# A four-layer graph network on one core: in the two single-head attentions every third step's capping and multiplying by edge counts is done by GpSimd

## The chip, the cores and the metric

The kernel runs on one core of a Trainium2 chip. The core has five instruction streams that run side by side and meet only at semaphores: TensorE (PE in the profile), the vector engine (DVE), the scalar engine (ACT), GpSimd (POOL), and SyncE (SP), which here only issues DMAs. The metric is the device time of one execution in microseconds (us), the median of several runs. Lower is better.

## The reference, cut to what matters

The program is one pass of four graph layers over 3125 nodes and 103125 edges. The change touches the last layer, which holds two graph attentions with a single head of 32 features each, one after the other:

```python
def _gat(h_in, src, dst, W, a_s, a_d, b):
    N = h_in.shape[0]
    h = h_in @ W
    e = jax.nn.leaky_relu((h @ a_s)[src] + (h @ a_d)[dst], 0.2)
    m = jax.ops.segment_max(e, dst, num_segments=N)
    ex = jnp.exp(e - m[dst])
    den = jax.ops.segment_sum(ex, dst, num_segments=N)
    alpha = ex / den[dst]
    out = jax.ops.segment_sum(alpha[:, None] * h[src], dst, num_segments=N)
    return out + b
...
h = jax.nn.relu(_gat(x, src, dst, W_g1, as_g1, ad_g1, b_g1))
h = jax.nn.relu(_gat(h, src, dst, W_g2, as_g2, ad_g2, b_g2))
```

The first layer has an attention of the same kind with four heads.

## The kernel before, in words

The edges are not walked one by one. Early in the program a matrix of counts is made in DRAM (`counts`): for each pair of source and destination node, how many edges join them. An attention is then dense. For a block of 125 source nodes (of 128 partitions) and a window of destination nodes it computes exp(score) for every pair, multiplies by the count, and lets TensorE sum over the source nodes. Pairs without an edge have count 0 and drop out.

The function `attention(n)` exists once for each engine; n = 0 is the four-head attention, n = 1 and n = 2 are the single-head ones. A single-head attention has two windows of 1563 and 1562 destination columns (`halves_d`), 25 source blocks each, so 50 steps. One step q is this chain:

1. DVE, `scores(q)`, line 2253: one `scalar_tensor_tensor` over 128 x 1563 float32. It reads two operands from SBUF and writes the slot `e1[q % 5]`. It increments `g_pre`.
2. ACT, line 1217: the exponential, in place in that slot. It increments `g_exp`.
3. DVE, `counted(q)`, line 2263: one `scalar_tensor_tensor`, min(e, 2.0) times the counts, in place. Both operands come from SBUF. It increments `g_mul`.
4. PE, line 1605: four matrix products of 391 columns (the last of 390 or 389), added up in four PSUM banks over the 25 blocks. The trace records each float32 product as two MATMUL rows, so a step has eight. It increments `g_mm`.

DVE's program order is scores(q), counted(q-2), scores(q+1), counted(q-1), and so on. `e1` has five slots (`RE=5`), so scores(q) first waits until `g_mm` says that the products of step q-5 are done. The counts come by DMA into a ring of four slots (`NCT=4`): SP, line 797, loads those of step q once step q-4 has been multiplied. SP takes its waits in the order of the steps.

GpSimd has no work in this part of the program. Its last work is the gather of edge features (line 986). Earlier it issues indirect DMAs for two scatters (lines 953 and 975), the second of which still runs while the four-head attention begins; each of these instructions reads a column of 128 indices out of SBUF. Elsewhere GpSimd has only memsets, iotas and affine selects of up to 480 columns.

The helper `settle` of the GpSimd program makes GpSimd wait for its own instruction before the next one.

## Time and profile before

| | |
|---|---|
| median of 3 runs | 6443.0 us (6439.95, 6443.0, 6450.62) |
| span of the profiled execution | 6438.6 us |
| DVE busy over the span | 4624.4 us, 72% |
| PE busy | 4806.3 us, 75% |
| GpSimd busy | 2881.2 us, 45%, none of it after 4767 us |
| first single-head attention | scores from 5865.2 us, last product done at 6042.7 us |
| second single-head attention | scores from 6185.1 us, last product done at 6362.6 us |

The span runs from the first to the last instruction of one execution under the hardware profiler. Its own device time beside the span isn't given; the three runs lie 1.4 to 12.0 us above the span, and the median 4.4 us. Busy shares are of the whole program. What the change is worth has to be read in the two stretches of some 177 us in which it acts.

### The profile page before, as it was taken

The numbers are of one execution on the slowest core, as the hardware profiler recorded it, in microseconds if no ns is written. First come the engines' busy times: TensorE is split into PE (matmuls) and PEld (weight loads), VectorE is DVE, ScalarE is ACT, GpSimd is POOL, SyncE is SP. The second block draws the span as 40 slices with busy tenths as digits, with TensorE's granted clock in tenths as the row PEclk, the third lists the DMA queues.
The fourth block names the chain that finished last, engine by engine and source line by source line (L and its number), as shares of the span: only waits on it lengthen the run. The fifth ranks groups of instructions, "written<-read, shape, count | busy, mean of one in ns | idle before, by whom it ended". The sixth has DMA issues, their size and how long they took to land.

```text
span 6438.6 us, 83860 instructions
## 1 busy us (share of the span) xinstructions
PE 4806.3 (75%) x23649; PEld 3414.6 (53%) x23649; DVE 4624.4 (72%) x5654; ACT 2192.1 (34%) x4386; POOL 2881.2 (45%) x3112
## 2 busy tenths in 40 slices
PE   7826999985888933477774777777778999974648
PEld 4415888874777823233332666666666555861213
DVE  9796776435877869899997888888885000159796
ACT  5623443333555334355552222222206000133223
POOL 0077777777777777740000777777740000000000
PEclk9999999997999955699996888878878999967777
DMA  9993444436888799832233666666641444126573
GB/s 245 280 225 89 139 139 139 137 125 220 293 288 285 244 339 332 274 116 70 72 74 99 219 215 221 217 216 218 219 112 48 144 154 152 40 73 218 176 227 127
DMA packets 695981, 1161.93 MB, mean 180 GB/s; under 512 B 268057, under 2 KB 483586, under 8 KB 681701
## 3 DMA queue, kind: packets, MB, share of 16 engines
q1 hardware_dynamic: 327403, 534.90, 28.6%
q0 software_dynamic: 134656, 328.87, 16.4%
q10 hardware_dynamic: 233594, 293.96, 13.1%
q8 instruction: 185, 3.03, 0.2%
q14 instruction: 143, 1.17, 0.1%
HBM read 672.47 MB, written 484.93 MB: 180 GB/s over the span
## 4 chain that ended last, share of the span: by engine, by line
DVE 30%; PE 29%; POOL 18%; issue 12%; DMA 6%; ACTq 2%; ACT 1%; SPq 1%; DVEq 0%; POOLq 0%
POOL slots_by_block_pair L953 13%; PE psall L1695 8%; PE psall L1544 8%; DVE arena L2253 6%; DVE arena L2263 6%; DVE arena L2224 6%; DMA arena<-table_x,arena 4%; PE psall L1628 4%; POOL arena L986 4%; DVE arena L2317 3%; DVE arena L2460 3%; ACTq L1132 2%; POOL idle L955 1%; PE psall L1402 1%; DMA arena<-counts 1%
## 5 line engine op out<-in xcount | busy, mean ns | idle before, releaser
L986 POOL DMA_INDIRECT arena<-table_x,arena x856 | 952.1, 1112 | 992.8 <-DMA arena<-slots_by_src 687.7
L953 POOL DMA_INDIRECT slots_by_block_pair<-arena x806 | 828.2, 1028 | 574.4 <-DVE arena L2009 315.1
L1605 PE MATMUL psall<-arena 128*65 128x313 f32 (+1 forms) x2800 | 868.1, 453 | 262.2 <-DVE arena L2263 262.2
L975 POOL DMA_INDIRECT slots_by_src<-arena,pos_s x806 | 838.4, 1040 | 253.3 <-issue 236.2
L1628 PE MATMUL psall<-arena 128*125 128x256 f32 x1712 | 579.3, 511 | 342.8 <-DVE arena L2317 342.8
L1143 ACT ACTIVATE arena<-psall 128x250 f32<-128x250 f32 (+2 forms) x1002 | 327.1, 368 | 1440.0 <-PE psall L1640 1043.3
L1544 PE MATMUL psall<-arena 128*128 128x250 f32 x2880 | 655.1, 388 | 164.1 <-DVE arena L2204 78.3
L1605 PEld LDWEIGHTS psall<-arena 128*65 128x65 f32 (+1 forms) x2800 | 337.4, 130 | 791.9 <-DVE arena L2263 403.8
L1511 PE MATMUL psall<-shared_w,arena 128*128 128x256 f32 x3264 | 750.3, 383 | 1.7 <-DVE arena L2158 1.7
L1544 PEld LDWEIGHTS psall<-arena 128*128 128x128 f32 x2880 | 557.1, 196 | 262.6 <-issue 194.4
L1628 PEld LDWEIGHTS psall<-arena 128*125 128x125 f32 x1712 | 439.5, 263 | 459.4 <-DVE arena L2317 362.8
L1511 PEld LDWEIGHTS psall<-shared_w,arena 128*128 128x128 f32 x3264 | 605.8, 191 | 76.1 <-DVE arena L2158 1.8
L2253 DVE SCALAR_TENSOR_TENSOR arena<-arena,as 128x625 f32<-128x625 f32 (+2 forms) x600 | 596.6, 1033 | 39.3 <-DMA arena<-dst_terms 38.4
L2263 DVE SCALAR_TENSOR_TENSOR arena<-arena 128x1250 f32<-128x1250 f32 (+2 forms) x350 | 543.0, 1553 | 1.5 <-issue 1.5
L1695 PE MATMUL psall<-arena 125*128 125x416 f32 (+4 forms) x1600 | 533.1, 495 | 2.8 <-ACT arena L1298 2.1
L1217 ACT ACTIVATE arena<-arena,asd 128x625 f32<-128x625 f32 x500 | 398.7, 817 | 334.2 <-DVE arena L2253 334.2
L2158 DVE TENSOR_TENSOR arena<-psall,shared_w 128x512 f32<-128x512 f32 x408 | 281.8, 691 | 319.0 <-PE psall L1511 318.9
L2434 DVE TENSOR_TENSOR tT<-arena 128x250 f32<-128x250 f32 x25 | 10.5, 420 | 635.1 <-ACT arena L1306 635.1
L1640 PE MATMUL psall<-arena 128*125 128x125 f32 x2880 | 392.3, 289 | 86.2 <-DVE arena L2346 78.8
L1640 PEld LDWEIGHTS psall<-arena 128*125 128x125 f32 x2880 | 368.6, 191 | 116.3 <-issue 102.5
L1695 PEld LDWEIGHTS psall<-arena 125*128 125x128 f32 x1600 | 302.7, 189 | 233.4 <-issue 127.8
L2224 DVE CUSTOM_DVE_ANT_1 arena<-arena,psall 125x2016 f32<-125x2016 f32 (+1 forms) x200 | 359.2, 1796 | 25.7 <-PE psall L1559 13.7
(326 smaller groups left out, 7223.6 us busy)
## 6 DMA issues: line engine op xcount, KB each, us to landing
arena<-slots_by_src SPq DMA_DIRECT2D x107, 1040.0 KB
filters<-arena ACTq DMA_DIRECT2D x204, 520.0 KB, 2.7
arena<-filters POOLq DMA_DIRECT2D x202, 520.0 KB, 5.5
slots_by_src<-shared_on SPq DMA_DIRECT2D x8, 9230.0 KB, 77.3
weights_out<-arena ACTq DMA_DIRECT2D x125, 320.0 KB, 3.1
arena<-counts SPq DMA_DIRECT2D x50, 781.5 KB, 4.4
counts<-arena ACTq DMA_DIRECT2D x125, 312.5 KB
weights_in<-arena ACTq DMA_DIRECT2D x125, 312.5 KB
```

What stands on the lines that cost most here:

```text
L953: G.indirect_dma_start(slots_c, bass.IndirectOffsetOnAxis(ap=pos_c[:, j, q:q + 1], axis=0), rec_c[:, c, :], None).then_inc(s["scattered_c" ...
L975: G.indirect_dma_start(slots_s, bass.IndirectOffsetOnAxis(ap=pos_s[:, c:c + 1], axis=0), ring_s[:, g % SLOTS, c % TG, :], None).then_inc(r ...
L986: G.indirect_dma_start(hg[:, f % 2, j, :], None, t_x1, bass.IndirectOffsetOnAxis(ap=pay_s[:, f % 2, j, S_IDX:S_IDX + 1].bitcast(I32), axis ...
L1511: last = MM(to, hidT[:, sl % 2, c, j * LANES:(j + 1) * LANES], wf2[:, c, :], start=(c == 0), stop=(c == 1))
L1544: MM(psall[:, bass.ds(half_at(mine[k], j), 2 * P)], ohs[sl][:, TG * k + j, :], ohw[sl][:, TG * k + j, :, :].rearrange("p a k -> p (a k)"), ...
L1605: last = MM(ps[gat_bank(n, wn, h_, c)][0:F + 1, 0:z - a], rows, g["e1"][:, q % g["RE"], a:z], start=(b == 0), stop=(b == NT - 1))
L1628: last = MM(sums_at(n), oh[:, f % 2, TS_G * g + j, :], hg[:, f % 2, TS_G * g + j, :], start=(j == 0), stop=(j == TS_G - 1))
L1640: MM(psall[0:P, bass.ds(half_at(words[k], j % TG), P)], wohd[:, r, j, :], wds[:, r, j, :], start=False, stop=False, skip_group_check=True) ...
L1695: last = MM(ps[4 * c + k][:, 0:z - a], fio[:, way, b, LANES * c:LANES * (c + 1)], a_ring[q % 3][0:P, a:z], start=(b == 0), stop=(b == NT - 1))
L2224: V.tensor_tensor_reduce(mjunk[:, 0:EVEN * (j1 - j0)].rearrange("p (b k) -> p b k", k=each), as_b[0:P, h_, cut].rearrange("p (b k) -> p b ...
L2253: V.scalar_tensor_tensor(g["e1"][:, q % g["RE"], 0:width], terms[:, H + h_, 0:width], as2[:, b, h_:h_ + 1], terms[:, h_, 0:width], ALU.add ...
L2263: V.scalar_tensor_tensor(a, a, 2.0, times, ALU.min, ALU.mult).then_inc(s["g_mul"], g["AT_ONCE"])
```

## The change

In the attentions n = 1 and n = 2 the steps with q % 3 == 1 (1, 4, ..., 49: 17 of 50) have their third link done by GpSimd. GpSimd has no instruction that caps and multiplies at once in this code, so it issues two: a `tensor_scalar` with min against 2.0, in place, and after a wait for that a `tensor_tensor` that multiplies by the counts. DVE's `counted` is left out in these steps. A new semaphore `g_mul_pool` counts GpSimd's steps; `multiplied(eng, n, q)` makes an engine wait for `g_mul_pool` where step q is GpSimd's and for `g_mul` where it is DVE's, and PE and SP use it.

```diff
--- before.py
+++ after.py
@@ -491,7 +491,7 @@
              cb_pay cb_oh  cb_mm cb_free cb_ev as_more
               x_neg x_tr x_cp x_mask x_max
              ab_made ab_turned ab_copied ab_out
-             g_pre g_exp g_mul g_mm g_outT g_tr g_fin g_mx g_own0 
+             g_pre g_exp g_mul g_mul_pool g_mm g_outT g_tr g_fin g_mx g_own0 
              e_onehot e_msg e_sum e_add rows_out
              wb_oh wb_mm wb_free wb_ev
              table_ready a_mm a_cp""".split()}
@@ -617,6 +617,18 @@
         STEPS = [len(g["WIN"]) * NT * g["H"] for g in GAT]
         OUTS = [len(g["WIN"]) * g["BANKS"] * g["H"] for g in GAT]
         g_steps = [sum(STEPS[:n]) for n in range(4)]
+
+        def by_pool(n, q):
+
+            return n > 0 and q % 3 == 1
+
+        def multiplied(eng, n, q):
+
+            earlier = [(m, k) for m in range(n) for k in range(STEPS[m])] + [(n, k) for k in range(q + 1)]
+            if by_pool(n, q):
+                eng.wait_ge(s["g_mul_pool"], sum(by_pool(m, k) for m, k in earlier))
+            else:
+                eng.wait_ge(s["g_mul"], sum(not by_pool(m, k) for m, k in earlier))
         APIECE = [[tuple((n * k + 3) // 4 for k in range(5)) for n in w_] for w_ in WI]
 
         def window_cuts(g, wn):
@@ -807,7 +819,7 @@
                     if q < done:
                         continue
                     if q >= g["NCT"]:
-                        sp.wait_ge(s["g_mul"], g_steps[n] + (q - g["NCT"] + 1) * g["H"])
+                        multiplied(sp, n, (q - g["NCT"] + 1) * g["H"] - 1)
                     counts_in(n, q)
                     if n == 0 and wn == NW - 1 and b == 4:
                         sp.wait_ge(s["g_pre"], (NW - 1) * NT * HEADS)
@@ -988,6 +1000,19 @@
                                                                    axis=0)).then_inc(feat_in[f % 2], 16)
 
 
+            for n in (1, 2):
+                g = GAT[n]
+                for q in range(STEPS[n]):
+                    if not by_pool(n, q):
+                        continue
+                    width = g["WIN"][q // NT][1]
+                    e = g["e1"][:, q % g["RE"], 0:width]
+                    wait_counts(pool, f"gat{n}", q)
+                    pool.wait_ge(s["g_exp"], g_steps[n] + q + 1)
+                    settle(G.tensor_scalar(e, e, 2.0, None, ALU.min))
+                    G.tensor_tensor(e, e, g["ct"][:, q % g["NCT"], 0:width], ALU.mult).then_inc(s["g_mul_pool"], 1)
+
+
         @block.scalar
         def _(act):
             A = nc.scalar.activation
@@ -1597,7 +1622,7 @@
                 for q in range(STEPS[n]):
                     wn, rest = divmod(q, NT * H)
                     b, h_ = divmod(rest, H)
-                    pe.wait_ge(s["g_mul"], g_steps[n] + q + 1)
+                    multiplied(pe, n, q)
                     for c, (a, z) in enumerate(window_cuts(g, wn)):
                         if b == 0 and wn >= again:
                             pe.wait_ge(s["g_outT"], out0 + each * (wn - again) + g["BANKS"] * h_ + c + 1)
@@ -2267,7 +2292,7 @@
                         scores(q)
                     if q >= 2 and q % g["AT_ONCE"] == g["AT_ONCE"] - 1 and g["AT_ONCE"] == 2:
                         counted(q - 3)
-                    if q >= 2 and g["AT_ONCE"] == 1:
+                    if q >= 2 and g["AT_ONCE"] == 1 and not by_pool(n, q - 2):
                         counted(q - 2)
 
             dve.wait_ge(s["x_max"], 2 * HEADS * NT)
```

The vector engine's order at the start of a single-head attention, before. The names in brackets are the semaphores waited for; `ct_ld` are the slots of the counts:

```order
L2253 SCALAR_TENSOR_TENSOR arena<-arena,as 128x1563 [waits ab_in0]
L2253 SCALAR_TENSOR_TENSOR arena<-arena,as 128x1563 x2
L2263 SCALAR_TENSOR_TENSOR arena<-arena 128x1563 [waits g_exp,ct_ld0]
L2253 SCALAR_TENSOR_TENSOR arena<-arena,as 128x1563
L2263 SCALAR_TENSOR_TENSOR arena<-arena 128x1563 [waits g_exp,ct_ld1]
L2253 SCALAR_TENSOR_TENSOR arena<-arena,as 128x1563
L2263 SCALAR_TENSOR_TENSOR arena<-arena 128x1563 [waits g_exp,ct_ld2]
L2253 SCALAR_TENSOR_TENSOR arena<-arena,as 128x1563 [waits g_mm]
L2263 SCALAR_TENSOR_TENSOR arena<-arena 128x1563 [waits g_exp,ct_ld3]
```

The same place of the same engine after the change, where line 2253 has become 2278 and line 2263 has become 2288:

```order
L2278 SCALAR_TENSOR_TENSOR arena<-arena,as 128x1563 [waits ab_in0]
L2278 SCALAR_TENSOR_TENSOR arena<-arena,as 128x1563 x2
L2288 SCALAR_TENSOR_TENSOR arena<-arena 128x1563 [waits g_exp,ct_ld0]
L2278 SCALAR_TENSOR_TENSOR arena<-arena,as 128x1563 x2
L2288 SCALAR_TENSOR_TENSOR arena<-arena 128x1563 [waits g_exp,ct_ld2]
L2278 SCALAR_TENSOR_TENSOR arena<-arena,as 128x1563 [waits g_mm]
L2288 SCALAR_TENSOR_TENSOR arena<-arena 128x1563 [waits g_exp,ct_ld3]
L2278 SCALAR_TENSOR_TENSOR arena<-arena,as 128x1563 [waits g_mm] x2
L2288 SCALAR_TENSOR_TENSOR arena<-arena 128x1563 [waits g_exp,ct_ld1]
```

The multiplication of step 1 (`ct_ld1`) is gone and two scores stand next to each other; so it goes every third step, five instructions where there were six.

GpSimd's new instructions for steps 1, 4 and 7, which stand at the end of its program, behind the last gather:

```order
L1012 TENSOR_SCALAR arena<-arena 128x1563 [waits g_exp,ct_ld1]
L1013 TENSOR_TENSOR arena<-arena 128x1563 [waits pool_go]
L1012 TENSOR_SCALAR arena<-arena 128x1563 [waits g_exp,ct_ld0]
L1013 TENSOR_TENSOR arena<-arena 128x1563 [waits pool_go]
L1012 TENSOR_SCALAR arena<-arena 128x1563 [waits g_exp,ct_ld3]
L1013 TENSOR_TENSOR arena<-arena 128x1563 [waits pool_go]
```

There are 34 such pairs, 17 in each attention. Nothing else moved on any engine.

## Rows read from the trace of the kernel before

**Rows 1.** The page's first line and its busy times.

```profile
span 6438.6 us, 83860 instructions
...
PE 4806.3 (75%) x23649; PEld 3414.6 (53%) x23649; DVE 4624.4 (72%) x5654; ACT 2192.1 (34%) x4386; POOL 2881.2 (45%) x3112
```

**Rows 2.** Windows of both attentions: busy us (instructions) by engine, PEclk, DMA share, GB/s.

```profile
5870.00:6034.00 164.00, 134.24 (x376) 38.35 (x376) 164.00 (x96) 78.13 (x53) 0.00 (x0) 0.98 0.69 225
6190.00:6354.00 164.00, 134.56 (x376) 38.56 (x376) 164.00 (x96) 78.12 (x53) 0.00 (x0) 0.98 0.70 225
```

**Rows 3.** Waits, 5860 to 6035 us: us in total, times, longest.

```profile
PE psall L1605 <- DVE arena L2263: 43.8, 45, 15.8
```

**Rows 4.** Timeline, first attention: start, duration, engine, line, [idle before <-releaser].

```profile
5884.30 1.78 DVE L2263 SCALAR_TENSOR_TENSOR arena<-arena 128x1563 f32<-128x1563 f32 x1
...
5884.42 1.60 ACT L1217 ACTIVATE arena<-arena 128x1563 f32<-128x1563 f32 x1 [1.85 <-DVE arena L2253]
...
5886.00 1.84 DVE L2253 SCALAR_TENSOR_TENSOR arena<-arena,as 128x1563 f32<-128x1563 f32 x1
...
5886.13 2.82 PE L1605 MATMUL psall<-arena 128*33 128x391 f32 x8 [0.63 <-DVE arena L2263]
...
5887.76 1.78 DVE L2263 SCALAR_TENSOR_TENSOR arena<-arena 128x1563 f32<-128x1563 f32 x1
```

**Rows 5.** Timeline, weight loads of PE at the first attention's start, low clock.

```profile
5873.04 0.18 PEld L1605 LDWEIGHTS psall<-arena 128*33 128x33 f32 x1 [0.47 <-issue]
5873.69 0.18 PEld L1605 LDWEIGHTS psall<-arena 128*33 128x33 f32 x1 [0.47 <-issue]
```

**Rows 6.** Timeline, end of the first attention: DVE's last multiplications, PE's last products.

```profile
6032.80 5.18 DVE L2263 SCALAR_TENSOR_TENSOR arena<-arena 128x1562 f32<-128x1562 f32 x3
...
6034.64 8.07 PE L1605 MATMUL psall<-arena 128*33 128x391 f32 x24 [0.64 <-DVE arena L2263]
```

**Rows 7.** Landing times of the count loads, line 797, 5860 to 6050 us.

```profile
DMA to landing us min/median/max: 4.1/4.3/5.4
```

**Rows 8.** Timeline in the four-head attention: GpSimd's indirect DMAs beside DVE.

```profile
2751.34 2.63 POOL L975 DMA_INDIRECT slots_by_src<-arena,pos_s  x1 [0.30 <-issue]
2751.67 1.46 DVE L2263 SCALAR_TENSOR_TENSOR arena<-arena 128x1250 f32<-128x1250 f32 x1
2753.04 1.65 DVE L2253 SCALAR_TENSOR_TENSOR arena<-arena,as 128x625 f32<-128x625 f32 x2
...
2754.27 2.62 POOL L975 DMA_INDIRECT slots_by_src<-arena,pos_s  x1 [0.30 <-issue]
```

**Rows 9.** Groups at 2700 to 2815 us, then at 2830 to 3300: busy, mean ns.

```profile
L975 POOL DMA_INDIRECT slots_by_src<-arena,pos_s x42 | 94.4, 2247 | 12.8 <-issue 12.2 <-DMA slots_by_src<-arena,pos_s 0.3 <-POOL idle L977 0.3
L2253 DVE SCALAR_TENSOR_TENSOR arena<-arena,as 128x625 f32<-128x625 f32 x79 | 65.3, 870 | 0.9 <-PE psall L1605 0.9
...
L2253 DVE SCALAR_TENSOR_TENSOR arena<-arena,as 128x625 f32<-128x625 f32 x322 | 266.3, 874 | 0.0
```

**Rows 10.** Timeline in the gather stage: DVE with one and with two SBUF operands.

```profile
4010.79 1.75 DVE L2335 TENSOR_TENSOR arena<-psall,arena 128x1536 f32<-128x1536 f32 x1
4010.95 0.95 POOL L986 DMA_INDIRECT arena<-table_x,arena  x1 [0.30 <-PE psall L1628]
...
4018.73 2.29 DVE L2317 TENSOR_TENSOR arena<-arena 128x2048 f32<-128x2048 f32 x1 [1.83 <-DMA arena<-table_x,arena]
4019.70 2.14 POOL L986 DMA_INDIRECT arena<-table_x,arena  x1 [0.30 <-issue]
```

**Rows 11.** Groups of GpSimd's own instructions by shape: busy us, mean ns.

```profile
L906 POOL MEMSET shared_on<- 128x480 f32 x1 | 0.5, 497 | 0.3 <-POOLq L2532 0.3
...
L917 POOL TENSOR_SCALAR_AFFINE_SELECT idn<-idn 128x128 f32<-128x128 f32 x1 | 0.3, 292 | 0.2 <-POOL tT L916 0.2
...
L916 POOL MEMSET tT<- 128x128 f32 x1 | 0.2, 194 | 0.0
```

**Rows 12.** Window of the gather stage, columns as in Rows 2.

```profile
4050.00:4200.00 150.00, 111.72 (x522) 93.81 (x522) 128.63 (x118) 33.67 (x81) 116.15 (x104) 0.81 0.68 219
```

## The prediction

> **What bounds the kernel now.** I read the page's totals first. DVE is busy for 72% of the span and GpSimd for 45% [rows 1], which says nothing about where. So I went to the windows of the two single-head attentions. There DVE is busy for 164.00 of 164.00 us, PE for 134, ACT for 78, GpSimd for nothing, and the DMA engines are used to 0.69 and 0.70 [rows 2]. The list of waits agrees: PE waits for DVE's multiplication in 45 of 50 steps, 43.8 us in all [rows 3]. DVE bounds these stretches.
>
> The timeline gives the pace. A multiplication starts at 5884.30 us, the next scores at 5886.00, the next multiplication at 5887.76 [rows 4]. So a step takes 3.46 us, 1.73 us per instruction from start to start (they last 1.84 and 1.78 us and overlap a little). In that step ACT works 1.60 us and PE 2.82 us. Three steps cost DVE 6 x 1.73 = 10.38 us. At the end DVE's last multiplications are done at 6032.80 + 5.18 = 6037.98 us and PE's last three steps at 6034.64 + 8.07 = 6042.71 us, 2.69 us a step [rows 6].
>
> **What the change takes away.** 34 multiplications of 1.73 us on the engine that bounds: 34 x 1.73 = 59 us, if what replaces them costs nothing.
>
> **What it adds: 34 pairs of GpSimd instructions over 128 x 1563 float32.** The trace has no such instruction on GpSimd. A memset of 480 columns takes 497 ns and one of 128 columns 194 ns; that is 0.86 ns per column and 84 ns fixed. An affine select, which reads as well as writes, takes 292 ns for 128 columns [rows 11]. Lower bound: every operand is read at the memset's rate, 1563 x 0.86 = 1.34 us for the cap with one operand. The multiplication has two operands; if they are read one after the other, it takes 2.69 us, together 4.0 us. Upper bound: everything in the affine select beyond 84 ns is a price per column, 208 / 128 = 1.62 ns, so 2.54 + 5.08 = 7.6 us. I take 5.0 us, nearer the lower bound, because most of the 98 ns that separate the select from the memset is likely a fixed start of a read.
>
> The Trainium skill, GPSIMD Engine Reference, section 3.1, gives 4497 ns for a two-operand addition of 2048 float32 columns and says that the two operands take turns on one read port. By this figure an estimate for the 1563 columns is 3.4 us for the multiplication; no run here shows it yet.
>
> **Whether this lies beside DVE's work.** Were it free to run, 5.0 us would fit into the 5 x 1.73 = 8.65 us that DVE then needs for three steps. But the trace shows GpSimd held up by just this kind of DVE instruction. In the four-head attention GpSimd's indirect DMAs, each of which reads a column of indices from SBUF, last 2.63 us: one starts at 2751.34, DVE's line 2263 (two SBUF operands) runs from 2751.67 to 2753.13, and GpSimd is done at 2753.97, 0.84 us after DVE's end [rows 8]. In the gather stage one lasts 0.95 us beside a DVE instruction with one operand in PSUM, and 2.14 us beside line 2317 with two in SBUF, again done 0.82 us after DVE's end [rows 10]. While this goes on in the four-head attention, 42 of them average 2247 ns, yet DVE's line 2253 takes 870 ns beside them and 874 ns later without them [rows 9]. So a DVE instruction with two SBUF operands keeps GpSimd from reading until it ends, and loses nothing itself as long as GpSimd's read is short. Both DVE instructions of the single-head attentions are of that kind and stand without a gap, and now GpSimd's read is 1563 columns long, once and then twice. What DVE loses to a long read no row shows. Its bounds: nothing (GpSimd only gets in when DVE stands still; see the rivals), or the whole of GpSimd's time.
>
> The rule that speaks against this change is in the Trainium skill, SBUF — State Buffer, "Who interferes with whom": a DVE instruction with two SBUF inputs contends with a GpSimd instruction that reads SBUF, and whichever starts second is fully blocked until the other ends. For the direction in which GpSimd waits, the trace agrees (2.63 us against 0.95 us). By the rule the sum is the one below; without it, it is the first rival's.
>
> **The sum, if the two engines take turns.** Three steps cost 8.65 us of DVE plus 5.0 us of GpSimd, and twice a DVE instruction can't overlap with its forerunner, 2 x 0.1 us: 13.85 us against 10.38, +3.47 us per pair. 34 x 3.47 = +118 us. At each attention's end PE has only the last step left when GpSimd finishes, where before it ended 6042.71 - 6037.98 = 4.7 us after DVE; one step is 2.7 us, so 2 us come back twice: -4. Sum +114 us. GpSimd's program has nothing else left to do by then (its last gather was at 4767 us), so nothing is queued behind its waits.
>
> Do other waits join? Counted from the start of a GpSimd step's scores: scores and exponential are over after 3.5 us. GpSimd may wait for two DVE instructions each time (in rows 8 it missed one boundary between DVE instructions and got the next): 3.5 + 3.5 + 1.5 + 3.5 + 3.5, then PE 2.8, 18.3 us. DVE wants the slot back nine instructions later, 9 x 1.73 + 5.0 = 20.6 us. It doesn't wait. PE waits for GpSimd in every third step, and the two steps behind it are multiplied by then; PE needs 3 x 2.8 = 8.5 of 13.85 us. The count loads land in 4.3 us, at most 5.4 [rows 7], and have four slots; SP, held by GpSimd's steps, issues at the latest some 12 us ahead. They are hidden.
>
> In time: median 6443.0 + 114 = 6557 us (against the profiled span, 6438.6 to some 6553). The span lies 4.4 us under the median of the runs shown, and I keep that distance.
>
> **Rivals.**
>
> *No collision for these instructions.* DVE saves 59 us. PE then needs 2.7 to 2.8 of each 2.88 us, so it can't make up its slow start (there its weight loads are 0.65 us apart, eight a step [rows 5]): about 2 us back per attention. The count loads would need 225 x 3.46 / 2.88 = 270 GB/s, a DMA share of 0.84, which fits. 6443 - 59 + 4 = 6388 us. For it: different hardware may read an index column than an operand. Against it: rows 8 and 10. It decides if GpSimd's pair lasts below 8.65 us and DVE's instructions keep 1.73 us. Chance 0.10.
>
> *GpSimd only gets in when DVE stands still.* Then a step of GpSimd's starts when DVE runs out of slots, and DVE goes on after GpSimd and PE are through: 8.65 + 5.0 + 2.8 + 0.5 for the semaphores = 17.0 us for three steps, +6.6, 34 x 6.6 = +224: 6667 us. For it: the missed boundary in rows 8. Against it: the next one was not missed. Chance 0.12.
>
> *PE's clock falls.* It is 0.98 over both stretches [rows 2] and 0.81 in the gather stage, where PE is busy 111.72 of 150 us and has longer pauses [rows 12]. With turns taken, PE would rest 5 of 14 us. At the lower level of 1.2 GHz a step is 8 x 0.65 = 5.2 us, three are 15.6 us: 34 x 5.2 = +177, 6620 us. But PE would then never rest, and at the start of the attention the clock rose while it did not. Chance 0.08.
>
> *Sharing column by column.* Each DVE instruction needs the read path for its columns only: from 874 ns at 625 columns to 1840 ns at 1563 it is 1.03 ns a column, 1.61 us. Then 5 x 1.61 + 4.0 = 12.1 us, +1.7: 34 x 1.7 = +58, 6501 us. Rows with a GpSimd instruction that was slowed in part, not stopped, would speak for it; there are none. Chance 0.10, of which 0.02 for so much overlap that no difference is left.
>
> *Turns taken*, the forecast: 0.60.
>
> **Range and chances.** Turns with the bounds of GpSimd's time: 4.0 us without lost overlap gives 34 x (4.0 - 1.73) - 4 = +73, 6516 us; 7.6 us gives 34 x 6.07 - 4 = +202, 6645 us. Taking in most of the column-wise case and the standstill gives 6500 to 6670 us. What is left out is the first rival and bits of the last. Measurement can't tell less than about 0.2%, 13 us, from no change. Faster 0.10, same 0.02, slower 0.88.
>
> **What the profile after would show.** If I am right: in the window of an attention, now some 230 us long, DVE and GpSimd together fill it, and either DVE instructions of 1.8 us appear as 3 to 5 us or gaps stand before them exactly as long as GpSimd's; GpSimd's cap and multiplication end or start at DVE's boundaries. If the first rival is right: DVE's instructions still start 1.73 us apart and each stretch is some 28 us shorter. A standstill would show as DVE waiting for PE's line 1630 in every third step; the clock rival as PEclk near 0.5. I am wrong altogether if GpSimd's reads of whole tensors go past DVE, or if one of its instructions takes well over 5 us by itself.

## The result and the profile after

| | before | after |
|---|---|---|
| median (lowest to highest, runs) | 6441.48 us (6435.77 to 6450.62, 4) | 6585.42 us (6580.68 to 6593.38, 4) |
| profiled execution: span, own time | 6438.6, not given | 6584.9, 6586.84 |

The change makes the kernel slower: ratio 1.0225, 95% interval 1.0209 to 1.0241, 144 us. The prediction was 6557 us, with a range of 6500 to 6670. The ratios in this document are taken over all the runs, so they can differ by up to 0.1% from the quotient of the two medians beside them.

The page after, its first lines and the row of the new cap. GpSimd gains 315 us of busy time, DVE gains 131 us although it lost 34 instructions [rows 1]:

```profile
span 6584.9 us, 83894 instructions
...
PE 4857.0 (74%) x23649; PEld 3421.2 (52%) x23649; DVE 4755.4 (72%) x5620; ACT 2191.8 (33%) x4386; POOL 3196.5 (49%) x3180
...
L1012 POOL TENSOR_SCALAR arena<-arena 128x1562 f32<-128x1562 f32 (+1 forms) x34 | 190.1, 5590 | 1418.4 <-ACT arena L1242 1418.4
```

Windows inside the two attentions, the columns those of [rows 2]. DVE is still busy all the time, with 76 instructions in 220 us where it did 96 in 164. PEclk is 0.83 where it was 0.98, and the DMA share is down from 0.69 to 0.50:

```profile
5870.00:6090.00 220.00, 150.26 (x347) 42.89 (x348) 220.00 (x76) 74.69 (x50) 139.66 (x30) 0.83 0.50 162
6250.00:6480.00 230.00, 151.13 (x348) 42.89 (x349) 220.36 (x77) 73.69 (x51) 139.68 (x30) 0.82 0.51 164
```

The timeline of one period of three steps, to set beside [rows 4] (scores are now line 2278, DVE's multiplications 2288, GpSimd's cap 1012 and multiplication 1013, PE's products 1630):

```profile
5901.75 1.83 DVE L2278 SCALAR_TENSOR_TENSOR arena<-arena,as 128x1563 f32<-128x1563 f32 x1
...
5901.92 5.67 POOL L1012 TENSOR_SCALAR arena<-arena 128x1563 f32<-128x1563 f32 x1 [5.19 <-ACT arena L1242]
...
5903.50 4.80 DVE L2288 SCALAR_TENSOR_TENSOR arena<-arena 128x1563 f32<-128x1563 f32 x1
...
5907.68 3.44 POOL L1013 TENSOR_TENSOR arena<-arena 128x1563 f32<-128x1563 f32 x1
5908.23 6.29 DVE L2278 SCALAR_TENSOR_TENSOR arena<-arena,as 128x1563 f32<-128x1563 f32 x2
...
5908.36 7.14 PE L1630 MATMUL psall<-arena 128*33 128x391 f32 x16 [3.67 <-DVE arena L2288]
5908.99 0.18 PEld L1630 LDWEIGHTS psall<-arena 128*33 128x33 f32 x1 [0.47 <-issue]
5909.65 0.18 PEld L1630 LDWEIGHTS psall<-arena 128*33 128x33 f32 x1 [0.47 <-issue]
...
5914.44 1.77 DVE L2288 SCALAR_TENSOR_TENSOR arena<-arena 128x1563 f32<-128x1563 f32 x1
...
5916.14 1.83 DVE L2278 SCALAR_TENSOR_TENSOR arena<-arena,as 128x1563 f32<-128x1563 f32 x1
```

Read it by ends. The cap is issued at 5901.92 while DVE's scores run until 5903.58; it ends at 5907.59. DVE's multiplication starts at 5903.50 and lasts 4.80 us instead of 1.77: stopped for 3.03 us. GpSimd's multiplication is issued at 5907.68, DVE ends at 5908.30, and now a score is stopped: two take 6.29 us instead of 3.59, 2.70 us more. The period is 5916.14 - 5901.75 = 14.39 us against 10.38 [rows 4].

DVE's two stops are 5.73 us; one DVE instruction less gives back 1.73; that is +4.00 us a period, and 34 x 4.0 = 136 us. Not every pair is like this one. In 16 of the 32 pairs that have DVE's work beside them GpSimd's multiplication is recorded as 3.97 us instead of 3.44, and it stops DVE for 3.23 us instead of 2.70, as here, where two scores take 6.82 us:

```profile
5892.76 3.97 POOL L1013 TENSOR_TENSOR arena<-arena 128x1563 f32<-128x1563 f32 x1
5893.31 6.82 DVE L2278 SCALAR_TENSOR_TENSOR arena<-arena,as 128x1563 f32<-128x1563 f32 x2
```

The end of the first attention:

```profile
6104.65 3.47 DVE L2288 SCALAR_TENSOR_TENSOR arena<-arena 128x1562 f32<-128x1562 f32 x2
...
6106.52 5.60 POOL L1012 TENSOR_SCALAR arena<-arena 128x1562 f32<-128x1562 f32 x1 [5.20 <-ACT arena L1242]
...
6112.20 2.95 POOL L1013 TENSOR_TENSOR arena<-arena 128x1562 f32<-128x1562 f32 x1
...
6115.21 2.81 PE L1630 MATMUL psall<-arena 128*33 128x391 f32 x8 [3.28 <-POOL arena L1013]
```

DVE is done at 6108.12. Cap, multiplication and one product of PE then stand one after another until 6118.02, 9.90 us, where it was 4.7 us before [rows 6]. At the end of the second attention it is 11.2 us (6499.38 to 6510.60), because PE's last step takes 4.13 us there instead of 2.81:

```profile
6506.47 4.13 PE L1630 MATMUL psall<-arena 128*33 128x391 f32 x8 [3.14 <-POOL arena L1013]
```

**A measure for the experiments.** From the start of the first scores to the end of the last product an attention took 177.5 us before (5865.21 to 6042.71; the second one too), and 249.6 and 250.9 us after. The rest of the program took 6083.6 and 6084.4 us. So the whole loss lies in the two attentions: (249.6 + 250.9 - 355.0) / 34 = +4.28 us per pair. In the profiled executions of the experiments the rest takes 6057 to 6108 us, though none changes it, so single per mille of the total say little, and I compare lengths.

### The profile page after: what moved, and what is told of

Same layout as the page of the kernel before. It is cut to its first block, busy times and chain, and to the rows that moved or that the text cites. A ratio compares the mean times of both kernels' runs of the same rounds, so it can differ in the third digit from the quotient of the medians.

```text
span 6584.9 us, 83894 instructions
## 1 busy us (share of the span) xinstructions
PE 4857.0 (74%) x23649; PEld 3421.2 (52%) x23649; DVE 4755.4 (72%) x5620; ACT 2191.8 (33%) x4386; POOL 3196.5 (49%) x3180
## 3 DMA queue, kind: packets, MB, share of 16 engines
q8 instruction: 185, 3.03, 0.2%
## 4 chain that ended last, share of the span: by engine, by line
DVE 32%; PE 29%; POOL 18%; issue 11%; DMA 6%; ACTq 2%; ACT 1%; SPq 1%; DVEq 0%; POOLq 0%
POOL slots_by_block_pair L965 13%; DVE arena L2278 10%; PE psall L1720 8%; PE psall L1569 8%; DVE arena L2249 5%; DVE arena L2288 5%; DMA arena<-table_x,arena 4%; POOL arena L998 4%; PE psall L1653 4%; DVE arena L2342 3%; DVE arena L2485 2%; ACTq L1157 2%; POOL idle L967 1%; PE psall L1427 1%; PE psall L1684 1%
## 5 line engine op out<-in xcount | busy, mean ns | idle before, releaser
L1630 PE MATMUL psall<-arena 128*65 128x313 f32 (+1 forms) x2800 | 927.5, 479 | 346.4 <-DVE arena L2288 332.7
L1012 POOL TENSOR_SCALAR arena<-arena 128x1562 f32<-128x1562 f32 (+1 forms) x34 | 190.1, 5590 | 1418.4 <-ACT arena L1242 1418.4
L1630 PEld LDWEIGHTS psall<-arena 128*65 128x65 f32 (+1 forms) x2800 | 353.6, 135 | 919.3 <-DVE arena L2288 455.9
L2278 DVE SCALAR_TENSOR_TENSOR arena<-arena,as 128x625 f32<-128x625 f32 (+2 forms) x600 | 692.8, 1195 | 37.4 <-DMA arena<-dst_terms 36.5
L2288 DVE SCALAR_TENSOR_TENSOR arena<-arena 128x1250 f32<-128x1250 f32 (+2 forms) x316 | 571.5, 1809 | 1.2 <-issue 1.2
```

What stands on the lines that cost most here:

```text
L1630: last = MM(ps[gat_bank(n, wn, h_, c)][0:F + 1, 0:z - a], rows, g["e1"][:, q % g["RE"], a:z], start=(b == 0), stop=(b == NT - 1))
L2278: V.scalar_tensor_tensor(g["e1"][:, q % g["RE"], 0:width], terms[:, H + h_, 0:width], as2[:, b, h_:h_ + 1], terms[:, h_, 0:width], ALU.add ...
L2288: V.scalar_tensor_tensor(a, a, 2.0, times, ALU.min, ALU.mult).then_inc(s["g_mul"], g["AT_ONCE"])
```

## The experiments

My theory: GpSimd's reads of SBUF and DVE's second SBUF operand exclude each other, and DVE stands for as long as GpSimd reads. Rivals: DVE is held by anything that GpSimd does; by its writes; only by one of the two instructions; or the time comes from the order of the steps and PE's slower clock.

| kernel | median us (lowest to highest, runs) | ratio to before | attentions, us | us per pair |
|---|---|---|---|---|
| 1 writes only | 6395.13 (6360.4 to 6401.73, 5) | 0.9922 [0.9905, 0.994] | 151.0, 150.9 | -1.56 |
| 2 cap only | 6490.7 (6484.05 to 6498.76, 4) | 1.007 [1.0052, 1.0088] | 199.6, 199.8 | +1.31 |
| 3 multiplication only | 6501.18 (6498.72 to 6508.91, 4) | 1.0084 [1.0067, 1.0102] | 198.7, 198.8 | +1.25 |
| 4 DVE reads PSUM | 6402.6 (6399.45 to 6409.31, 4) | 0.9928 [0.9911, 0.9944] | 155.9, 156.7 | -1.25 |
| 5 control, no pairs | 6438.57 (6419.17 to 6452.09, 10) | 1.0006 [0.9991, 1.002] | 179.1, 179.1 | |
| 6 multiplication, scores from PSUM | 6433.09 (6417.9 to 6457.72, 10) | 1.0006 [0.9993, 1.0019] | 172.7, 175.0 | -0.21 |
| 7 pair, scores from PSUM | 6465.24 (6463.65 to 6470.92, 4) | 1.0051 [1.0032, 1.007] | 201.6, 178.0 | +0.72 |
| 8 pair in every sixth step | 6523.09 (6500.94 to 6542.29, 4) | 1.0135 [1.0097, 1.0173] | 216.2, 216.3 | +4.31 |
| 9 as 6, five count slots | 6430.59 (6419.73 to 6448.32, 12) | 0.9987 [0.9975, 0.9999] | 170.2, 169.6 | -0.45 |
| 10 as 7, five count slots | 6457.48 (6433.81 to 6474.95, 12) | 1.0031 [1.0016, 1.0047] | 188.8, 183.4 | +0.51 |

The kernel before, beside them: 6449.87 us for 1 to 4, 6430.15 for 5 to 8, 6438.62 for 9 and 10. The last column is (sum of both lengths - 355.0) by 34 pairs, 18 in kernel 8.

### 1. GpSimd only writes

Cap and multiplication are left out in GpSimd's steps, and four memsets write the tile instead:

```diff
-                    settle(G.tensor_scalar(e, e, 2.0, None, ALU.min))
-                    G.tensor_tensor(e, e, g["ct"][:, q % g["NCT"], 0:width], ALU.mult).then_inc(s["g_mul_pool"], 1)
+                    for _ in range(3):
+                        settle(G.memset(e, 1.0))
+                    G.memset(e, 1.0).then_inc(s["g_mul_pool"], 1)
```

> In every third step of the single-head attentions GpSimd writes the slot of the exponentials with four memsets of 1563 columns (about 1.4 us each) and neither caps nor multiplies; nobody multiplies in these steps. GpSimd reads nothing. Theory of the read path (a GpSimd instruction that reads SBUF keeps a DVE instruction with two SBUF operands from starting, and the other way round): DVE's instructions stay 1.73 us apart, 34 of them are gone, about 6441 - 59 + 4 = 6386 us. Rival (any GpSimd instruction beside DVE costs DVE its time, or the hand-over by semaphores does): about 5.7 us per pair come on top as in the changed kernel, 6550 us or more.

Timeline:

```profile
5902.94 1.85 DVE L2279 SCALAR_TENSOR_TENSOR arena<-arena,as 128x1563 f32<-128x1563 f32 x1
5903.09 4.32 POOL L1013 MEMSET arena<- 128x1563 f32 x3 [2.89 <-ACT arena L1243]
5904.70 1.79 DVE L2289 SCALAR_TENSOR_TENSOR arena<-arena 128x1563 f32<-128x1563 f32 x1
...
5906.40 3.60 DVE L2279 SCALAR_TENSOR_TENSOR arena<-arena,as 128x1563 f32<-128x1563 f32 x2
...
5907.46 1.40 POOL L1014 MEMSET arena<- 128x1563 f32 x1
```

GpSimd is busy 5.7 us of each period, as long as it stops DVE in the change, and DVE's instructions keep 1.85 and 1.79 us. So neither GpSimd's work as such, nor its writes, nor the order of the steps costs anything; this is the speed that the offload would have had (-1.56 of the possible -1.73 us per pair). What stops DVE is in the reading.

### 2 and 3. The cap alone, the multiplication alone

One of the two lines above stays in each kernel, the other is left out in GpSimd's steps (2 leaves out the multiplication by the counts, 3 the cap).

> GpSimd only caps in every third step (one tensor_scalar); the multiplication by the counts is left out there. In the changed kernel a DVE instruction that meets the cap takes 4.80 instead of 1.77 us. Theory of the read path: 34 x (3.03 - 1.73) = +44 us against the kernel before, 6485 us. Rival (the loss comes from the slots: GpSimd's step lasts 9.2 us and DVE or PE must wait for it): with one instruction of 5.7 us or less the step fits and the kernel is faster than before, about 6386 us.

> GpSimd only multiplies by the counts in every third step (one tensor_tensor, two operands); the cap at 2.0 is left out there. In the changed kernel a DVE instruction that meets it takes 4.53 instead of 1.83 us. Theory of the read path: 34 x (2.70 - 1.73) = +33 us against before, 6474 us; together with the run that only caps, the extra DVE time of the two adds up to the changed kernel's 5.7 us per step. Rival of the slots: 6386 us, faster than before. Third possibility, that two operands need twice the read path of one: 2 x 3.03 us, +147 us.

Timeline of kernel 2, then of kernel 3 (line numbers are one lower):

```profile
5917.00 1.83 DVE L2277 SCALAR_TENSOR_TENSOR arena<-arena,as 128x1563 f32<-128x1563 f32 x1
...
5917.17 5.68 POOL L1012 TENSOR_SCALAR arena<-arena 128x1563 f32<-128x1563 f32 x1 [4.26 <-ACT arena L1241]
...
5918.76 4.80 DVE L2287 SCALAR_TENSOR_TENSOR arena<-arena 128x1563 f32<-128x1563 f32 x1
```

```profile
5901.02 1.83 DVE L2277 SCALAR_TENSOR_TENSOR arena<-arena,as 128x1563 f32<-128x1563 f32 x1
...
5901.18 5.03 POOL L1012 TENSOR_TENSOR arena<-arena 128x1563 f32<-128x1563 f32 x1 [5.18 <-ACT arena L1241]
...
5902.78 5.08 DVE L2287 SCALAR_TENSOR_TENSOR arena<-arena 128x1563 f32<-128x1563 f32 x1
```

The cap stops DVE for 3.03 us (4.80 - 1.77). The multiplication's stop has two sizes, as in the change: in 16 of the 32 steps of kernel 3 the DVE instruction takes 4.9 to 5.1 us, as shown (5.08 - 1.77 = 3.31), and in the other 16 it takes 4.4 to 4.5, a stop of 2.5 to 2.8. The expectation of kernel 3 was worked out from the smaller stop alone, 2.70, and the kernel came out above it. By the lengths the stops are 1.31 + 1.73 = 3.04 and 1.25 + 1.73 = 2.98 us on average, 6.02 together; in the change they are 4.28 + 1.73 = 6.01. They simply add up. The multiplication reads twice as much as the cap and doesn't stop DVE twice as long.

### 4. DVE takes its second operand from PSUM

GpSimd's cap and multiplication are as in the change. DVE's scores and its multiplications read one operand from a PSUM column, repeated over the width, in place of the terms and the counts; the result is not the attention's. Both windows sum into PSUM banks 0 to 3, which frees bank 7:

```diff
-            return 2 * h + c if GAT[n]["H"] > 1 else 4 * (wn % 2) + c
+            return 2 * h + c if GAT[n]["H"] > 1 else c
...
+                return ps[7][:, 511:512].to_broadcast([LANES, width])
...
-                                           terms[:, h_, 0:width], ALU.add, ALU.max).then_inc(s["g_pre"], 1)
+                                           terms[:, h_, 0:width] if n == 0 else const_at(wn, width), ALU.add, ALU.max).then_inc(s["g_pre"], 1)
...
+                    if n > 0:
+                        a, times = g["e1"][:, q % g["RE"], 0:width], const_at(q // NT, width)
```

> GpSimd does its full pair as in the changed kernel. DVE's scores and its multiplications take their second operand from one PSUM column instead of SBUF (the destination terms and, in DVE's steps, the counts are left out), so they have one SBUF operand; both windows use the same four PSUM banks for the sums, so that the column's bank is free, which costs some 2 us per attention. Theory of the read path: both engines run at full pace side by side, DVE's instructions stay near 1.73 us, GpSimd's cap and multiplication get shorter than 5.67 and 3.44 us, about 6390 us. Rival (the two engines disturb each other whatever DVE reads, or GpSimd's step is too long for the slots): DVE's instructions are still stretched or wait, 6500 us or more.

Timeline:

```profile
5905.06 1.84 DVE L2281 SCALAR_TENSOR_TENSOR arena<-arena,as,psall 128x1563 f32<-128x1563 f32 x1
5905.85 4.15 POOL L1012 TENSOR_SCALAR arena<-arena 128x1563 f32<-128x1563 f32 x1 [2.06 <-DMA arena<-counts]
5906.81 1.78 DVE L2293 SCALAR_TENSOR_TENSOR arena<-arena,psall 128x1563 f32<-128x1563 f32 x1
...
5908.50 3.59 DVE L2281 SCALAR_TENSOR_TENSOR arena<-arena,as,psall 128x1563 f32<-128x1563 f32 x2
5910.08 2.95 POOL L1013 TENSOR_TENSOR arena<-arena 128x1563 f32<-128x1563 f32 x1
```

GpSimd starts in the midst of DVE's instructions, ends in their midst, and no one waits: 1.84 and 1.78 us on DVE, 4.15 and 2.95 us on GpSimd. The same pair of GpSimd instructions costs +4.28 us where DVE has two SBUF operands and -1.25 where it has one. This settles the cause; kernel 10 below shows the same for the scores with the real terms in PSUM. It also gives what no row before could: the durations undisturbed. The cap takes 4.15 us every time. The multiplication takes 2.95 us in 18 steps and 3.52 in the other 16, though nothing stops it here, so the two sizes of its stop come from two lengths of its own. The cap with its one operand is the longer one. Of the cap's 4.15 us DVE stands only 3.03, of the multiplication's 2.95 or 3.52 us 2.70 or 3.23. In the timeline of the change the cap's recorded end comes 1.06 us after DVE went on, if DVE then ran for its undisturbed 1.77 us (5908.30 - 1.77 = 5906.53 against 5907.59).

The long multiplications are those of the same steps of both attentions (1, 4, 16, 19, 22, 37, 40 and 43) in the change and in kernels 3, 4 and 6. In kernel 9, which differs from kernel 6 by a fifth slot for the counts and in nothing else, the 32 that don't start beside a DVE multiplication all take 3.5 us. Step 7, for one, takes 2.95 us in kernel 6 (at 5914.65) and 3.51 in kernel 9 (at 5901.13). So the length goes by the pair of slots in which the two operands lie (exponentials q % 5, counts q % 4, and q % 5 for both with five slots). What it is about them, no run shows.

The Trainium skill, SBUF — State Buffer, "Who interferes with whom", says that a DVE instruction with two SBUF inputs contends with a GpSimd instruction that reads SBUF, and doesn't with one that only writes or when at most one DVE input is in SBUF. Kernels 1 to 4 agree on all counts (0, 3.03, 2.5 to 3.3 and 0 us of stop). Its "fully blocks" for the whole instruction is, by the records, 1.1 us too long for the cap.

### 5 to 7. Could the offload pay?

Kernel 5 is the control: in kernels 5 to 7 the scores' second terms are copied once per window into PSUM banks 4 to 7, so that at least the scores are free of the collision. In 5 DVE does all steps.

```diff
+                    larger = terms[:, h_, 0:width]
+                    if n > 0:
+                        larger = psall[:, 2048:2048 + width]
+                        if rest == 0:
+                            dve.wait_ge(s["g_pre"], g_steps[n] + q)
+                            link(V.tensor_copy(larger, terms[:, h_, 0:width]))
...
-                                           terms[:, h_, 0:width], ALU.add, ALU.max).then_inc(s["g_pre"], 1)
+                                           larger, ALU.add, ALU.max).then_inc(s["g_pre"], 1)
```

Kernels 6 and 7 have GpSimd's steps again and put DVE's two multiplications of a period apart from its two scores in a row; 6 leaves the cap out in GpSimd's steps, 7 computes everything:

```diff
-                    if q >= 2 and g["AT_ONCE"] == 1 and not by_pool(n, q - 2):
-                        counted(q - 2)
+                    if g["AT_ONCE"] == 1 and q >= 3 and q % 3 != 2:
+                        counted(q - 3 if q % 3 == 0 else q - 2)
```

> GpSimd does nothing in the attentions; DVE does all 50 steps as before. One of the two rows of destination terms (the one that scores reads as its second operand) is copied once per window into four PSUM banks by DVE, scores reads it there, and both windows share the four other banks for the sums. A control for the next two: four copies of about 1.8 us and some 2 us per attention for the shared banks, 10 us over the kernel before, about 6455 us, if a PSUM operand costs DVE no more than an SBUF one (that is what the run with the PSUM column showed: 1.78 and 1.84 us).

> As the control, but in every third step GpSimd multiplies by the counts (the cap at 2.0 is left out in these steps), and DVE's order has two scores side by side where GpSimd's multiplication falls. Scores now has one SBUF operand. Theory of the read path: GpSimd's 2.95 us lie beside two scores (3.46 us) and stop nothing; 34 x 1.73 = 59 us less than the control, some 10 us back because PE (2.7 of 2.88 us a step) becomes tight: about 6405 us, faster than the kernel before. Rival (DVE is stopped by GpSimd whatever its operands, or the sole cause was the number of GpSimd instructions): as the run that only multiplies, 6500 us.

> As the previous one, but with cap and multiplication, so that the whole computation is done. Theory of the read path: the cap (reads for 3.0 us) lies beside two scores, the multiplication meets one scores and then a DVE multiplication and stops that for about 1.3 us; three steps 8.65 + 1.3 = 9.95 us against 10.38: 34 x 0.43 = 15 us less than the control, about 6440 us, within measurement of the kernel before. Rival: as the changed kernel, 6585 us.

The control costs 1.6 us per attention, so the copies and the shared banks are nearly free. Kernels 6 and 7 missed their expectations, 6433 us against 6405 and 6465 against 6440. The waits of kernel 6 in its first attention show a new one that I had not reckoned with (us in total, times, longest):

```profile
POOL arena L1012 <- DMA arena<-counts: 92.0, 14, 8.7
```

A count slot is given back only after DVE's multiplication, which now comes up to two scores later. My reading is that the next load into it was late for GpSimd for that; kernels 9 and 10 test it. In kernel 7 it is 53.1 us in 14 waits. The two attentions of kernel 7, the same program, differ by 23.6 us: in the first DVE waits 12.7 us for PE (1.2 in the second), its multiplications are stretched by 6 us more, and PE ends 4.8 us later behind it. What sets the two apart stays open.

### 8. Half as many pairs

```diff
-            return n > 0 and q % 3 == 1
+            return n > 0 and q % 6 == 1
```

> The changed kernel with GpSimd's pair in every sixth step (q % 6 == 1, 9 per attention, 18 in all) instead of every third. Theory of the read path: the price is one per pair, 144 / 34 = 4.2 us each: 18 x 4.2 = +76, about 6520 us. Rival of the slots or of PE's clock (the loss comes because the steps crowd each other): with half as many pairs most of it is gone, within 20 us of the kernel before or faster by up to 18 x 1.73 = 31 us.

By lengths 77.5 us for 18 pairs, 4.31 us a pair; by the medians 93 us. The cost goes by the pair, not by how close pairs lie. Here the cap misses a boundary between two DVE instructions, as GpSimd's DMA did in [rows 8]:

```profile
6001.37 1.84 DVE L2278 SCALAR_TENSOR_TENSOR arena<-arena,as 128x1562 f32<-128x1562 f32 x1
...
6001.54 7.36 POOL L1012 TENSOR_SCALAR arena<-arena 128x1562 f32<-128x1562 f32 x1 [13.79 <-ACT arena L1242]
6003.12 1.77 DVE L2288 SCALAR_TENSOR_TENSOR arena<-arena 128x1562 f32<-128x1562 f32 x1
...
6004.82 9.26 DVE L2278 SCALAR_TENSOR_TENSOR arena<-arena,as 128x1562 f32<-128x1562 f32 x2
...
6008.98 3.45 POOL L1013 TENSOR_TENSOR arena<-arena 128x1562 f32<-128x1562 f32 x1
```

The cap waits through a whole multiplication (1.77 us, undisturbed) and gets in one boundary later; two scores then take 9.26 us instead of 3.6, 5.66 more. GpSimd's instruction grows by the missed one, DVE's loss doesn't. What decides whether a boundary is missed stays open.

### 9 and 10. Five count slots

Kernels 6 and 7 with NCT=5 in place of 4 (tile, semaphores and table of uses alike):

```diff
-        ct3 = view(o_3, LANES, 4 * WIDE).rearrange("p (r d) -> p r d", r=4)
+        ct3 = view(o_3, LANES, 5 * WIDE).rearrange("p (r d) -> p r d", r=5)
...
-        CT_USE = dict(maxima=(NT, 2), gat0=(NW * NT, 3), sums=(4 * NT, 3), gat1=(2 * NT, 4), gat2=(2 * NT, 4))
+        CT_USE = dict(maxima=(NT, 2), gat0=(NW * NT, 3), sums=(4 * NT, 3), gat1=(2 * NT, 5), gat2=(2 * NT, 5))
```

> As the run with the terms in PSUM and GpSimd multiplying alone (the cap is left out in GpSimd's steps), with five slots for the counts instead of four. In that run GpSimd waited for the counts in 14 steps per attention, up to 8.7 us, started late and fell beside DVE's multiplications. Theory of the read path: once the counts are there, GpSimd's 2.95 us lie beside two scores, 34 x 1.73 = 59 us come off the control (8 us over the kernel before), about 10 us go to PE: 35 to 45 us faster than the kernel before. Rival (it was not the late counts; two engines cannot overlap even with one SBUF operand): no change against the run with four slots, the same as before.

> The full computation: terms in PSUM, cap and multiplication by GpSimd in every third step, two scores side by side, five slots for the counts. With four slots it was 35 us slower than before. Theory of the read path: the cap lies beside two scores, the multiplication meets one scores and then stops a DVE multiplication for 1.3 us: 15 us off the control, 0 to 10 us faster than the kernel before, no difference that this measurement tells. Rival (GpSimd's 7.1 us per pair are themselves too long for the order of the slots): still 20 to 35 us slower than before.

Both missed again (9 is 8 us faster than the kernel before instead of 35 to 45, 10 is 19 us slower instead of 0 to 10 faster), though the wait for counts is gone from both lists. Kernel 9, a period:

```profile
5930.40 1.84 DVE L2283 SCALAR_TENSOR_TENSOR arena<-arena,as,psall 128x1563 f32<-128x1563 f32 x1 [0.34 <-PE psall L1629]
5932.16 1.78 DVE L2293 SCALAR_TENSOR_TENSOR arena<-arena 128x1563 f32<-128x1563 f32 x1
...
5933.99 8.08 PE L1629 MATMUL psall<-arena 128*33 128x391 f32 x24 [1.00 <-DVE arena L2293]
5935.61 1.78 DVE L2293 SCALAR_TENSOR_TENSOR arena<-arena 128x1563 f32<-128x1563 f32 x1
5937.31 1.83 DVE L2283 SCALAR_TENSOR_TENSOR arena<-arena,as,psall 128x1563 f32<-128x1563 f32 x1
5937.47 3.52 POOL L1012 TENSOR_TENSOR arena<-arena 128x1563 f32<-128x1563 f32 x1 [5.56 <-ACT arena L1241]
...
5939.48 1.84 DVE L2283 SCALAR_TENSOR_TENSOR arena<-arena,as,psall 128x1563 f32<-128x1563 f32 x1 [0.34 <-PE psall L1629]
```

GpSimd's multiplication, 3.52 us long, costs DVE nothing here, and the period is 9.08 us instead of 10.38. What limits it now is PE and the five slots of exponentials: PE works 8.08 us of each 9.08 and waits 1.00 for the late multiplication, and DVE waits for PE to give a slot back. In the first attention:

```profile
DVE arena L2283 <- PE psall L1629: 11.7, 17, 2.1
```

Of the 17 x 1.73 = 29.4 us that DVE is spared there, 11.7 go into these waits, 3.2 into stretched multiplications (61.8 us for 33 instead of 33 x 1.775; the first GpSimd multiplication meets one: 3.51 us); DVE's part is 161.9 us (5875.01 to 6036.91) instead of 172.8, 10.9 less, and PE ends 8.3 us after it instead of 4.7. Of the 3.6 us between, 1.7 are the second window's copy into PSUM, which lies inside the stretch, and 1.5 the overlap of neighbours that is lost at each of the 18 gaps (0.08 us each); 0.4 stay open. The net is -7.3 us, -7.9 in the second.

Kernel 10, the whole computation, a period of 10.21 us:

```profile
5937.51 5.49 POOL L1012 TENSOR_SCALAR arena<-arena 128x1563 f32<-128x1563 f32 x1 [0.17 <-ACT arena L1242]
5938.90 3.58 DVE L2284 SCALAR_TENSOR_TENSOR arena<-arena,as,psall 128x1563 f32<-128x1563 f32 x2
...
5942.41 1.78 DVE L2294 SCALAR_TENSOR_TENSOR arena<-arena 128x1563 f32<-128x1563 f32 x1
...
5943.08 4.48 POOL L1013 TENSOR_TENSOR arena<-arena 128x1563 f32<-128x1563 f32 x1
5944.11 1.83 DVE L2284 SCALAR_TENSOR_TENSOR arena<-arena,as,psall 128x1563 f32<-128x1563 f32 x1
...
5945.86 3.34 DVE L2294 SCALAR_TENSOR_TENSOR arena<-arena 128x1563 f32<-128x1563 f32 x1
```

The cap lies beside two scores that read PSUM and costs nothing (3.58 us for two). The multiplication then reaches into DVE's own multiplication, which still has two SBUF operands: 3.34 us instead of 1.78. So 1.56 us is lost and 1.73 gained, and elsewhere in the attention the stop is larger (89.8 us for 33 of them in the first, 31 us more than undisturbed, 1.8 a pair). The fifth slot has a price of its own here: it makes all of GpSimd's multiplications the long ones. With four slots, in kernel 7, thirteen of DVE's multiplications take 2.8 us and eleven 3.3; in kernel 10 twenty-seven take 3.3 and none 2.8. The whole is no faster than the kernel before.

None of these beats the kernel before by a margin worth having: 9 is 0.13% below it, [0.9975, 0.9999], and leaves out the cap in a third of the steps; the one with the whole computation, 10, is 0.3% above.

## Why the prediction came out as it did

- **What bounds the stretches.** Right, and still so after: DVE is busy for all of 220.00 us.
- **Turns taken.** Right. Two DVE instructions a period lie stretched beside GpSimd's, and kernels 1 and 4 show that it is the second SBUF operand against GpSimd's read. The first rival (6388 us) is what those two kernels look like, 6395 and 6403 us: its arithmetic was right, its condition isn't met here.
- **The size of the pair is the term that was off.** I put 5.0 us, "nearer the lower bound, because most of the 98 ns that separate the select from the memset is likely a fixed start of a read", and 0.2 us of lost overlap, 5.2 in all. From its first scores to its last multiplication DVE took 172.8 us before and 239.7 after; with the 17 x 1.73 us that it is spared this makes 96.3 us of stops for the 16 pairs beside it, 6.02 each. 32 x (6.02 - 5.2) = +26 us of the 31 by which the attentions grew more than forecast (145.5 against 114). The select's slope, which I discounted, was the better sign for the cap: 1.62 ns a column gives 2.54 us, and it takes 4.15 by itself, above even my upper bound for one operand; the multiplication takes 2.95 or 3.52 against 2.69 to 5.08. The pair, 7.1 or 7.7 us by itself, lies at my upper bound of 7.6 or just over it, and DVE doesn't stand for all of it. That the forecast came as near as it did is in part luck: GpSimd's time by itself was put some 2.4 us a pair too low, and I had not foreseen that 1.4 us of it would not stop DVE. The bounds also left out the fixed 84 ns of each instruction. The estimate of 3.4 us from the Trainium skill, GPSIMD Engine Reference, section 3.1, lies between the 2.95 and 3.52 measured for the multiplication.
- **The -4 us at the ends.** In the first attention PE did have one step left when GpSimd finished, 2.81 us, as I said. But with DVE done nothing hides any part of GpSimd's work, 7.0 us from DVE's end to the end of the multiplication: 9.9 - 4.7 = 5.2 us more behind DVE, less the 1.73 that DVE is spared, +3.4 instead of the +1.5 of the sum. In the second attention it is 11.2 - 4.7 = 6.5, +4.8, because PE's last step was slow as well. Together that is the other 5 us.
- **The 145.5 us from the stops shown.** 16 x 5.73 + 16 x 6.26 = 192 us of stops, less 34 x 1.73 = 59, plus 5.2 + 6.5 at the ends: 145.
- **Slots and counts hidden.** Right. In both attentions DVE's scores wait for nothing but the destination terms, as before (19.3 us, 2):

```profile
DVE arena L2278 <- DMA arena<-dst_terms: 18.9, 2, 9.6
```

  The standstill (6667 us) is refuted by this and by DVE's unbroken busy time. Its sign, a missed boundary, does occur (kernel 8), but GpSimd gets the next one.
- **PE's clock.** It did fall, from 0.98 to 0.83, with weight loads 0.65 us apart after the pause of 3.67 us in the period shown, the lower of its two levels (1.2 GHz). "PE would then never rest" was why I gave this 0.08 only; what happened is in between: in that period PE is back at the lower level after the pause and rises again while it works (the 16 rows behind the pause take 7.14 us, the eight before it 2.82). Within the attentions it cost nothing, since PE is done long before DVE is. At the end of the second it cost 1.3 us: after a pause of 3.14 us PE's last step took 4.13 us, with a granted clock of 0.67; in the first, after 3.28 us, it took 2.81 at 1.00.
- **Column-wise sharing.** Refuted in the change: DVE's instruction and GpSimd's lie one behind the other by their ends, up to the 1.1 us at the cap's end, and the cap, which reads one operand, stops DVE about as long as the multiplication, which reads two.

## What to carry to other kernels

An engine that stands idle is no free engine: before moving work to GpSimd, look at what its neighbour on DVE reads. If DVE's instructions there have two SBUF operands and GpSimd's reads SBUF, add most of GpSimd's time to DVE's (here 6.0 of 7.1 to 7.7 us); the move pays only if this stop is shorter than the instruction that DVE is spared, here 6.0 us against 1.73. If one DVE operand can stand in PSUM, or GpSimd only writes, the two run side by side; then see to it that the slots which the moved step now holds longer (counts, exponentials) are enough, since the next wait took back over half of the gain.

## What I had not expected of the hardware

- On GpSimd the minimum with a constant, one operand, takes 4.15 us for 128 x 1563 float32, the multiplication of two operands 2.95 or 3.52 us, a memset 1.40 us (kernels 4 and 1).
- Which of the two it is goes by the slots in which its operands lie: with four slots for the counts 2.95 us in 9 of 17 steps, the same ones in every kernel, with five slots 3.5 us in all of them that didn't start beside a DVE multiplication (kernels 4, 6 and 9).
- If a DVE instruction that was held up then takes its undisturbed time, one held up by the cap goes on 1.06 us before the cap's recorded end, one held up by the multiplication 0.2 us before it (5911.12 against 5908.23 + 2.70 = 5910.93).
- At a boundary between two DVE instructions that stand without a gap GpSimd gets in, though not always at the first: caps of 5.67 us became 7.36 to 7.38 us in kernels 2 and 8, with no further loss to DVE.
